# Expert stage: slot indices loaded once, gathers issued ahead on GpSimd, down weights rounded on ScalarE

**Profiler page.** How to read it: one execution, slowest core, us unless ns; L and a number is a source line. 1 busy time by engine, 2 the same in 40 slices (tenths; PEclk the granted TensorE clock), 3 DMA queues, 4 the chain that set the end, 5 groups by cost and what they waited for, 6 DMA issues and landing times. The chain is left out here.

```text
span 2118.5 us, 36700 instructions
## 1 busy us (share of the span) xinstructions
PE 1956.0 (92%) x10850; PEld 1625.9 (77%) x10850; DVE 1514.4 (71%) x2540; ACT 1092.9 (52%) x2350; POOL 785.1 (37%) x569
## 2 busy tenths in 40 slices
PE   4999999889999999999999999999988989879998
PEld 3678788668888788888788888888877878766776
DVE  6677876367777677777777777777767676646765
ACT  2345543256666566666666666666643434331211
POOL 1057701062110521005201033111058888858662
PEclk9999999989999999999999999999989999998999
DMA  5233332231221111211112111112147776768986
GB/s 215 86 125 119 100 118 71 87 107 46 71 61 36 52 51 52 75 46 51 49 46 84 41 54 49 49 31 90 39 156 242 226 245 225 241 186 262 285 252 171
DMA packets 152421, 243.11 MB, mean 115 GB/s; under 512 B 31186, under 2 KB 72274, under 8 KB 147796
## 3 DMA queue, kind: packets, MB, share of 16 engines
q1 hardware_dynamic: 102688, 157.15, 23.7%
q10 hardware_dynamic: 34740, 46.38, 7.0%
q0 software_dynamic: 14848, 37.81, 6.0%
HBM read 173.96 MB, written 67.31 MB: 114 GB/s over the span
## 5 line engine op out<-in xcount | busy, mean ns | idle before, releaser
L838 ACT ACTIVATE pt_hi<-p_tr 128x512 fp32r<-128x512 f32 (+3 forms) x640 | 341.8, 534 | 313.9 <-PE p_tr L979 305.2
L908 DVE TENSOR_TENSOR pt_lo<-p_tr,pt_hi 128x512 fp32r<-128x512 f32 (+3 forms) x640 | 390.4, 610 | 155.5 <-ACT pt_hi L838 150.6
L824 ACT ACTIVATE prob<-p_s,neg_max 128x512 f32<-128x512 f32 (+3 forms) x640 | 396.9, 621 | 69.3 <-DVE neg_max L901 30.1
L896 DVE TENSOR_REDUCE chunk_max<-p_s 128x1 f32<-128x512 f32 (+2 forms) x576 | 358.1, 622 | 67.5 <-PE p_s L959 59.3
L979 PE MATMUL p_tr<-cst,prob 128*128 128x128 f32 x2176 | 345.1, 274 | 6.7 <-issue 6.4
L753 POOL TENSOR_TENSOR q_hi<-pair_raw,cst 128x512 fp32r<-128x512 f32 x64 | 82.6, 1290 | 677.1 <-PE p_s L959 602.8
L979 PEld LDWEIGHTS p_tr<-cst,prob 128*128 128x128 f32 x2176 | 268.8, 141 | 66.7 <-issue 7.4
L73 PE MATMUL p_o<-pt_hi,v_hi 128*128 128x512 f32 (+3 forms) x640 | 284.6, 445 | 29.7 <-DVE head_out L926 27.3
L954 PE MATMUL p_s<-k_hi,q_hi 128*128 128x512 f32 (+3 forms) x640 | 239.4, 374 | 17.6 <-POOL k_lo L756 14.0
L958 PE MATMUL p_s<-k_lo,q_hi 128*128 128x512 f32 (+3 forms) x640 | 245.3, 383 | 0.0
L959 PE MATMUL p_s<-k_hi,q_lo 128*128 128x512 f32 (+3 forms) x640 | 236.1, 369 | 0.0
(11 more groups left out here) (204 smaller groups left out, 4170.1 us busy)
## 6 DMA issues: line engine op xcount, KB each, us to landing
pair_raw<-in_wgu SPq DMA_DIRECT2D x32, 1024.0 KB, 7.1
qk_heads<-t SPq DMA_DIRECT2D x80, 256.0 KB, 2.6
pair_raw<-qk_heads SPq DMA_DIRECT2D x80, 256.0 KB, 3.3
inv_cols<-inverse_sums ACTq DMA_DIRECT2D x64, 256.0 KB, 3.2
o_heads<-head_out ACTq DMA_DIRECT2D x64, 256.0 KB, 2.4
dn_raw<-in_wdn SPq DMA_DIRECT2D x32, 512.0 KB, 3.6
pair_raw<-o_heads SPq DMA_DIRECT2D x16, 1024.0 KB, 11.3
expert_rows<-rows_out ACTq DMA_DIRECT2D x32, 384.0 KB, 5.9
```

What stands on the lines that cost most here:

```text
L824: nc.scalar.activation(prob[:, m % HU, 0:w], p_s[:, m % SRING, 0:w], ACT.Exp, bias=neg_max[:, row % NRING:row % NRING + 1], accum_out=chun ...
L838: nc.scalar.activation(pt_hi[:, m % PRING, x:TG], p_t[:, m % TRING, x:TG], ACT.Copy)\
L896: v.tensor_reduce(chunk_max[:, row % NRING, c:c + 1], s, AX.X, ALU.max).then_inc(max_chain, 1)
L908: v.tensor_tensor(pt_lo[:, m % PRING, x:TG], p_t[:, m % TRING, x:TG], pt_hi[:, m % PRING, x:TG].bitcast(F32), ALU.subtract).then_inc(pt_re ...
```

**Starting point.**

- time, median of 3 runs: 2135.31 us (2125.34 to 2143.6)
- the profiled execution: 2120.29 us, span 2118.5 us, mean granted clock 0.971
- busy over the span: PE 1956.0 us (92%), DVE 1514.4 (71%), ACT 1092.9 (52%), POOL 785.1 (37%)
- the expert stage: from 1551 us to about 1895 us of the span
- 1650 to 1700 us, inside it: PE 43.08 of 50 us, DVE 35.49, ACT 19.52, POOL 43.32, DMA share 0.76 at 239 GB/s
- 1400 to 1450 us, in attention: PE 49.01 of 50 us, POOL 5.16, DMA share 0.13

**Reference program.**

```python
xn = layernorm(x)
s = attention(xn)                      # 16 heads, 4 key/value heads, head size 128, causal, rotary
scores = sqrt(softplus(xn @ gate_w.T))
top6 = top_k(scores + bias, 6)         # 32 experts, each with 192 slots; weights normalised, times 1.5
xb[e, slot] = xn[token]                # first come, first served; what overflows is dropped
inter = silu(xb @ w_gate[e].T) * (xb @ w_up[e].T)      # 192x512 by 512x256, twice
yb = inter @ w_down[e].T                               # 192x256 by 256x512
routed = weighted sum of each token's 6 rows of yb
shared = swiglu expert applied to every token
out = x + s * silu(routed + shared)
```

**Modification.**

- The token index of every slot is loaded in one transfer near the end of attention into a 96 x 64 tile, in place of four small transfers there and two for each later expert. The slots of an expert are numbered so that partition p has slots 2p and 2p+1, in the index tile and in the rows that are stored.
- GpSimd's expert loop is unrolled. In each turn the gather of e+2 comes first, as soon as the transposes of e are done, and then the rest (`dn_lo`) of the down weights of e. The one-element `turn` instruction goes.
- The rounding of the down weights (`dn_hi`) moves from GpSimd to ScalarE, after the eviction of the previous expert.
- The loads of the down weights move from SyncE's queue to ScalarE's.

```diff
@@ attend, sync
-            for e in range(2):
-                for h in range(2):
-                    sp.dma_start(keep["index"][:, e, h:h + 1], d["slot_token"][e * CAP + h * HALF:e * CAP + (h + 1) * HALF, :])\
-                      .then_inc(index_loaded, 16)
+            sp.dma_start(keep["index"].rearrange("p (e h) -> p e h", h=2), d["slot_token"].rearrange("(e p h) o -> p e (h o)", e=E, h=2)).then_inc(index_loaded, 16)
@@ experts, sync
-                sp.wait_ge(x_psum, e + 1)
-                for h in range(2):
-                    sp.dma_start(index[:, b, h:h + 1], d["slot_token"][bass.ds(e * CAP + h * HALF, HALF), :])\
-                      .then_inc(index_loaded[b], 16)
                 sp.wait_ge(gu_ready, e + 1)
                 sp.dma_start(gu_raw[:, b, :, :], ins["wgu"][bass.ds(e, 1)].rearrange("e p c n -> p (e c) n")).then_inc(gu_loaded[b], 16)
-                load_down(e, b)
-
-            def load_down(e, b):
-                sp.wait_ge(dn_ready, e + 1)
-                sp.dma_start(dn_raw[:, b, :, :], ins["wdn"][bass.ds(e, 1)].rearrange("e p c n -> p (e c) n")).then_inc(dn_loaded[b], 16)
@@ experts, gpsimd
-            def gather(e, b):
-                pool.wait_ge(x_psum, e + 1)
-                pool.wait_ge(index_loaded[b], 16 * (e - b) + 32)
-                turn(nc, tick, ones, turned, e)
-                for h in range(2):
-                    pool.indirect_dma_start(rows[:, b, h, :], None, d["xn"],
-                                            bass.IndirectOffsetOnAxis(ap=index[:, b, h:h + 1], axis=0),
-                                            bounds_check=T - 1, oob_is_err=False).then_inc(gathered[b], 16)
-
-            def split_down(e, b):
-                pool.wait_ge(dn_loaded[b], 8 * (e - b) + 16)
-                pool.wait_ge(y_done, e + 1)
-                blocks = lambda m: m.rearrange("p a (u v) -> p (a u) v", v=P)
-                nc.gpsimd.tensor_tensor(blocks(dn_hi[:, b, :, :]), blocks(dn_raw[:, b, :, :]),
-                                        ones.unsqueeze(1).to_broadcast([P, NI * C // P, P]), ALU.mult).then_inc(dn_hi_ready, 1)
+            pool.sem_inc(dn_ready, CR)
+            for e in range(E):
+                b = e % 2
+                if e + 2 < E:
+                    pool.wait_ge(x_psum, e + 1 + CR)
+                    for h in range(2):
+                        at = 2 * (e + 2) + h
+                        pool.indirect_dma_start(rows[:, b, h, :], None, d["xn"],
+                                                bass.IndirectOffsetOnAxis(ap=index[:, at:at + 1], axis=0),
+                                                bounds_check=T - 1, oob_is_err=False).then_inc(gathered[b], 16)
                 pool.wait_ge(dn_hi_ready, e + 1)
                 nc.gpsimd.tensor_tensor(dn_lo[:, b, :, :], dn_raw[:, b, :, :], dn_hi[:, b, :, :].bitcast(F32),
                                         ALU.subtract).then_inc(dn_ready, 1)
-            with pool.Fori(0, E // 2 - 1) as i:
-                for b in range(2):
-                    split_down(2 * i + b, b)
-                    gather(2 * i + b + 2, b)
@@ experts, scalar
-                act.dma_start(d["expert"].rearrange("(e h p) c -> e p h c", h=2, p=HALF)[bass.ds(e, 1)]
+                act.dma_start(d["expert"].rearrange("(e p h) c -> e p h c", h=2, p=HALF)[bass.ds(e, 1)]
                               .rearrange("e p h c -> p (e h) c"), rows_out[:, b, :, :]).then_inc(stored[b], 16)
+            def down_weights(e, b):
+                act.wait_ge(dn_loaded[b], 8 * (e - b) + 16)
+                act.wait_ge(y_done, e + 1)
+                nc.scalar.activation(dn_hi[:, b, :, :], dn_raw[:, b, :, :], ACT.Copy).then_inc(dn_hi_ready, 1)
+
+            def load_down(e, b):
+                act.wait_ge(dn_ready, e + 1)
+                act.dma_start(dn_raw[:, b, :, :], ins["wdn"][bass.ds(e, 1)].rearrange("e p c n -> p (e c) n")).then_inc(dn_loaded[b], 16)
...
                 evict(e - 1, 1 - b)
                 store(e - 1, 1 - b)
+                if tokens_ahead:
+                    down_weights(e + 1, 1 - b)
+                if weights_ahead:
+                    load_down(e + 2, b)
```

More of the change, by code:

```diff
@@ L800, in _ @@
             pool.wait_ge(v_split, 4 * KV + 4)
-            pool.wait_ge(index_loaded, 64)
+            pool.wait_ge(index_loaded, 16)
             for e in range(2):
@@ L804, in _ @@
                     pool.indirect_dma_start(token_rows[:, e, h, :], None, d["xn"],
-                                            bass.IndirectOffsetOnAxis(ap=keep["index"][:, e, h:h + 1], axis=0),
+                                            bass.IndirectOffsetOnAxis(ap=keep["index"][:, 2 * e + h:2 * e + h + 1], axis=0),
                                             bounds_check=T - 1, oob_is_err=False).then_inc(rows_gathered, 16)
@@ L1020, in experts @@
         shared, x = (keep["rows_raw"][:, :].rearrange("p (a b c) -> p a b c", a=2, b=2)[:, a, :, :] for a in range(2))
-        tick, dn_raw = sb("tick", [1, 1]), sb("dn_raw", [P, 2, NI, C])
+        dn_raw = sb("dn_raw", [P, 2, NI, C])
         gu_hi, gu_lo = sb("gu_hi", [P, 2, NC, 2 * I], F32R), sb("gu_lo", [P, 2, NC, 2 * I], F32R)
@@ L1030, in experts @@
         ident = keep["cst"][0:HALF, C_ID:C_ID + HALF]
-        ones = keep["cst"][:, C_ONES:C_ONES + P]
         p_x, p_gu, p_y = ps("p_x", [P, 2, 512]), ps("p_gu", [P, 2, 2, 512]), ps("p_y", [P, 2, 512])
-        index_loaded, gathered, gu_loaded, dn_loaded, stored = (
-            both(n) for n in ("index_loaded", "gathered", "gu_loaded", "dn_loaded", "stored"))
+        gathered, gu_loaded, dn_loaded, stored = (both(n) for n in ("gathered", "gu_loaded", "dn_loaded", "stored"))
         wo_loaded, wo_hi_ready, wo_ready = sem("wo_loaded"), sem("wo_hi_ready"), sem("wo_ready")
@@ L1041, in experts @@
             sem(n) for n in ("gu_done", "esilu_ready", "inner_ready", "in_hi_ready", "in_ready"))
-        y_done, y_evicted, turned = sem("y_done"), sem("y_evicted"), sem("turned")
+        y_done, y_evicted = sem("y_done"), sem("y_evicted")
         ahead_loaded = sem("ahead_loaded")
@@ L1052, in load @@
             def load(e, b):
-                sp.wait_ge(x_psum, e + 1)
-                for h in range(2):
-                    sp.dma_start(index[:, b, h:h + 1], d["slot_token"][bass.ds(e * CAP + h * HALF, HALF), :])\
-                      .then_inc(index_loaded[b], 16)
                 sp.wait_ge(gu_ready, e + 1)
                 sp.dma_start(gu_raw[:, b, :, :], ins["wgu"][bass.ds(e, 1)].rearrange("e p c n -> p (e c) n")).then_inc(gu_loaded[b], 16)
-                load_down(e, b)
-            def load_down(e, b):
-                sp.wait_ge(dn_ready, e + 1)
-                sp.dma_start(dn_raw[:, b, :, :], ins["wdn"][bass.ds(e, 1)].rearrange("e p c n -> p (e c) n")).then_inc(dn_loaded[b], 16)
             for b in range(2):
                 sp.sem_inc(gu_loaded[b], 16)
-                sp.sem_inc(index_loaded[b], 32)
-                load_down(b, b)
+                sp.dma_start(dn_raw[:, b, :, :], ins["wdn"][b]).then_inc(dn_loaded[b], 16)
             sp.dma_start(wo_raw[:, :, :], ins["wo"][:, HEADS - 1:HEADS, :]).then_inc(wo_loaded, 16)
@@ L1105, in split_down @@
                                         ALU.subtract).then_inc(dn_ready, 1)
-            pool.sem_inc(dn_ready, CR)
-            pool.sem_inc(turned, 3)
-            with pool.Fori(0, E // 2 - 1) as i:
-                for b in range(2):
-                    split_down(2 * i + b, b)
-                    gather(2 * i + b + 2, b)
-            split_down(E - 2, 0)
-            split_down(E - 1, 1)
         @block.scalar
@@ L1158, in _ @@
             weights(1, 1)
+            down_weights(0, 0)
             gate(0, 0)
@@ L1161, in _ @@
             weights(2, 0)
+            down_weights(1, 1)
+            load_down(2, 0)
             project_weights(HEADS - 1, 1)
@@ L1450, in build @@
         keep |= {"pair_raw": sb("pair_raw", [P, 2, NG * TG]), "rows_raw": sb("rows_raw", [P, NT * HD]),
-                 "index": sb("index", [HALF, 2, 2], U32)}
+                 "index": sb("index", [HALF, 2 * E], U32)}
         attend(nc, ins, d, keep)
```

**Outcome.** The edit saved 2.6% of the run time.

The kernel takes 2077.83 us after the change (median of 4 runs, 2075.8 to 2080.1) against 2133.77 us before (median of 4, 2125.34 to 2143.6): ratio 0.9743, 95% interval 0.9715 to 0.9771, 55.9 us less. The gain lies in the expert stage. From the first silu of the stage to the last, TensorE did 31 steps in 326.3 us before (1565.1 to 1891.4) and in 271.7 us after (1567.1 to 1838.8): 10.53 and 8.76 us for each, 54.6 us in all.

What follows compares the result with a forecast made beforehand. The prediction took TensorE, held up by late token gathers in the expert stage, as the bound. Terms of -36.5 us idle, -15 us slow clock and +5 us new waits and busier DMA gave -46 us: 2089 us, range 2070 to 2115.

Steps and rivals of the forecast that it cites:

- The gathers' landing holds up TensorE: Expert stage: TensorE, the engine with most work, idled 36.5 us before transposes in waits ended by a gather's landing.
- The 36.5 us in 15 waits: TensorE's idle time before the expert stage's transposes, ended by gathers landing; taken off whole in the forecast.
- The gather of e+2 can go a whole step earlier, with no split in front of it: GpSimd's expert loop: the earlier gather's landing leaves TensorE's path, removing 36.5 us of idle time.
- A stall costs 1 to 1.5 us of slow clock, 15 to 20 us in all: TensorE, expert stage: transposes and matmuls after each stall run at the lower clock; 15 us taken off.
- the sum: Whole forecast: -36.5 us of idle, -15 us of slow clock, +5 us for new waits and busier DMA: -46 us.
- +5 us for new waits and busier DMA: Cost added to the forecast: new waits, and DMA, already at a share of 0.76, getting busier; 5 us.
- The undisturbed step: TensorE's start-to-start time for one expert without a stall, about 9.0 us, against 10.7 us in the stage.
- GpSimd's turn falls from 9.4 to 6.4 us: GpSimd's time for each expert in the expert stage, claimed to fall from about 9.4 to 6.4 us.
- ScalarE has room: ScalarE, busy 20 of 50 us, can take a copy of 1024 columns for each expert, about 1.0 us.
- the slow outcome: ScalarE's copy and wait delay silu and tokens some 3 us in 32 steps: about 2180 us; slower by over 1%, 0.03.

**Why the time was forecast about right and the reason only in part.**

The prediction was 2089 us (2070 to 2115); measured were 2077.83 us. It forecast 46 us less and 55.9 us less came.

**The main cause.** Rounding the down weights on ScalarE instead of GpSimd is the largest single part of the gain. In the kernel before, GpSimd rounded (2.8 us), took the rest (3.6 us) and issued two gathers (2.4 us) for each expert, 8.8 us by themselves and as much as TensorE's undisturbed step, with a wait for the down product on top. With the rounding moved and nothing else changed the kernel took 2090.59 us against 2126.05, 35.5 us less (ratio 0.9839 of the 0.9743 that all parts gave). With the gather already ahead of the split, moving the rounding took it from 2099.1 to 2078.21 us, 20.9 us less. With the changed kernel's index load and loop, the whole split on GpSimd and the gather behind it, the kernel took 2119.96 us; with the rounding on ScalarE, the down loads on its queue and the gather still behind, 2072.69 us.

**"The gathers' landing holds up TensorE": right, but the size was read too high.** The 36.5 us in 15 waits that the forecast took off count one stall twice, once for its matmul and once for its weight load. Who waited for the gathered rows in the kernel before (us, times):

```profile
  PE p_x L1234: 33.2, 14
  PEld p_x L1234: 3.3, 1
```

So the matmuls stood still for 33.2 us in 14 stalls, and in the changed kernel no transposes wait for a gather.

**"The gather of e+2 can go a whole step earlier, with no split in front of it": true, and not what paid.** This is the step that failed; what paid was the time taken off GpSimd between the down product and the gather. With the rounding on ScalarE and the gather put back behind the rest of the weights, the kernel took 2072.69 us (ratio 0.9724, interval 0.9698 to 0.975), no slower than the changed one (0.9743, 0.9715 to 0.9771). The old order was late only because of what it stood behind and beside. In one turn of the kernel before, the down product ended at about 1684.1 us, rounding and rest ran to 1690.96, the gather's second half started at 1692.56 and TensorE got it at 1700.27, 16.2 us after the down product. TensorE's undisturbed steps leave some 13.9 (1667.5, where the down product ends, to 1681.42 in the kernel with the old order and the rounding on ScalarE), and there the second half starts 7.1 us after the down product, not 8.5. The rest of the difference is in the landing. The margin was small: with the rounding moved alone, and so with small index loads beside the gather, a one-element instruction in front of it and the down loads on SyncE's queue, the old order still left 16.0 us of idle time in 14 stalls. Which of these matters stays open. The forecast took off the stalls whatever would remove them, so its near hit says nothing for this reason; there it was luck.

**The order without the move is worth 20.9 us.** With the index load already changed, putting the gather ahead while the whole split stayed on GpSimd took the kernel from 2119.96 to 2099.1 us. No gather was late, yet steps took 9.45 us: VectorE was busy 49.14 of 50 us, because its instructions waited for GpSimd's (the rest of the inner product took 2.62 us in place of 0.56), and TensorE waited for VectorE. The prediction took the move only as room on GpSimd and a copy on ScalarE, and did not see VectorE.

**"A stall costs 1 to 1.5 us of slow clock, 15 to 20 us in all": right in size.** From the first silu of the stage to past the last, TensorE's idle time fell by 33.4 us and its busy time by 20.6 us (294.47 to 273.83), while the granted clock rose from 0.94 to 1.00; the sum had 36.5 and 15. The eight transposes that the estimate rests on (1.51 us after an idle 3.96) are not the usual case: of the 14 late groups four took 1.5 us and the others 0.87 to 0.98, and an idle 2.01 us was followed by 1.53 where an idle 3.11 was followed by 0.88. Much of the slow time lies in the down product's matmuls behind them: 0.72 and 0.63 us each after the stall of 3.96 us and up to 0.63 after that of 3.11, where undisturbed ones take 0.39 to 0.40. The Trainium skill, "TensorE: Matmul & The Clock Gate", section "What's actually happening", says that the clock is throttled by default and that activity releases it; the rows agree in that the granted clock was 0.94 with the stalls and 1.00 without.

**"+5 us for new waits and busier DMA": they did not come.** In the expert stage TensorE had 50.00 of 50 us busy in each stretch from 1600 to 1800 us, at a DMA share of 0.85 to 0.86. In the stage the sum was 46.5 us and 54.6 came: these 5 us and 5.6 more of slow clock than was taken, less 3.1 of idle time that was not there, make most of the difference. What the forecast left out, the combine stage, took 8.5 us more in the profiled executions. The undisturbed step, taken as 9.0 us, is 8.76.

**"GpSimd's turn falls from 9.4 to 6.4 us": it fell further,** to 4.5 us of busy time (2.43 and twice 1.02), 4.8 with the gap between the two gathers, since the rest of the weights takes 2.4 in place of 3.6 us. The prediction's own parts, 3.6 and 2.4, would have given 6.0. It had carried over a duration that held only beside VectorE's instructions.

**ScalarE has room: right.** The copy took 1.06 us, ScalarE was busy 30 to 32 of 50 us, and TensorE waited for neither silu nor tokens (but for 2.0 us near the start of the stage, as before), so the slow outcome that the prediction priced did not come.

**What to carry to other kernels.**

When a gather or a load comes late, add up the turn of the engine that issues it before reordering it, and compare that with the step that it has to feed: here taking 2.8 us off GpSimd and nothing else gave 35.5 us, and with the other parts in place it was enough in either order, while the better order with the work left in place gave 20.9 us and filled another engine. A duration of GpSimd or VectorE that has two sizes in one trace (2.4 and 4.3 us) is a sign that the two engines hold each other up; count the smaller one as work, and ask what the other loses. A program order in which the producer of an operand stands behind its own late consumer turns a small delay into a large one, as an added 2.4 us for each expert did here: steps went from 8.8 to 12.4 us (that this order is the reason for so much was argued and not isolated).

**What the runs showed of the hardware.**

GpSimd's and VectorE's instructions on SBUF take turns, where VectorE reads two operands from SBUF (and in one case where it reads one). The kernel before, VectorE and GpSimd in the same stretch:

```profile
1693.38 4.89 DVE L1180 TENSOR_TENSOR gu_lo<-pair_raw,gu_hi 128x2048 fp32r<-128x2048 f32 x1
```

```profile
1693.72 2.39 POOL L1101 TENSOR_TENSOR dn_hi<-dn_raw,cst 128x1024 fp32r<-128x1024 f32 x1
1696.19 4.28 POOL L1104 TENSOR_TENSOR dn_lo<-dn_raw,dn_hi 128x1024 fp32r<-128x1024 f32 x1
```

Alone they take 2.28 (`gu_lo`), 2.38 (`dn_hi`) and 2.37 us (`dn_lo`), 7.03 us together, and the three end 7.09 us after the first began (1693.38 to 1700.47): nothing was gained by running them at once. The Trainium skill, "SBUF — State Buffer", section "SBUF: two separate sides", calls the port pair that the two engines share an exclusive lock and no split of bandwidth, taken also by a VectorE instruction with two SBUF inputs, and says that whichever starts first has it for the whole instruction. The rows agree on the lock and not on who gets it: `gu_lo` is recorded as starting 0.34 us before `dn_hi`, and it was `dn_hi` that took its undisturbed time. `in_hi`, a cast with one SBUF input, was held too: 2.70 us in place of 0.36, from 1667.31 us on, while `dn_hi` ran from 1667.40 to 1669.78 in the kernel with the gather ahead and the whole split on GpSimd. `et_lo` and `inner`, which have one input in PSUM, kept their 0.94 to 0.96 and 0.54 us throughout.

The gather instruction on GpSimd is held as well: 0.96 us as a rule, and 2.72 us in the kernel with an added rounding that nobody reads, where it started at 1688.08 us while `gu_lo` ran from 1687.68 to 1689.96.

The gathers' landing is long and depends on the company: a median of 4.9 us before, 4.2 after, 7.1 with the gather ahead and the split on GpSimd, 7.1 also in the changed kernel with the down loads on SyncE's queue, and 3.2 in the kernel with the added rounding, where the DMA share was 0.60; against 1 us of issue for each half. The store landed in 3.5 in place of 5.9 us and the down load in 5.1 in place of 3.6 us; neither was on TensorE's path. The two adjacent rows for each partition are not enough to explain the store: with the same store and the down loads back on SyncE's queue it took 6.2 us.
